# Two attention layers on one core: first head of the next batch among the output product, last batch out of the loop, one batch in the prologue of layer 1

**Profile.** How to read it: one execution, slowest core, us unless ns; L and a number is a source line. 1 busy time by engine, 2 the same in 40 slices (tenths; PEclk the granted TensorE clock), 3 DMA queues, 4 the chain that set the end, 5 groups by cost and what they waited for, 6 DMA issues and landing times.

```text
span 3025.0 us, 36755 instructions
## 1 busy us (share of the span) xinstructions
PE 2712.6 (90%) x12260; PEld 1647.1 (54%) x12260; DVE 2084.8 (69%) x3781; ACT 1293.1 (43%) x2307; POOL 359.5 (12%) x212
## 2 busy tenths in 40 slices
PE   4698998999989999899996578989999999999977
PEld 3576876788778877687775223323323233233234
DVE  3799876888758887578875576777677567557511
ACT  0132332333323333233333256664676556556641
POOL 2798002000020000200003000011001001001000
PEclk7799998999989999899998689998999999999998
DMA  8000303001030010200103324442223113113000
GB/s 255 8 14 7 137 11 112 8 3 40 11 112 4 7 40 11 108 8 7 40 11 132 117 79 113 113 102 47 79 57 76 31 41 75 31 45 70 16 20 10
DMA packets 129530, 167.00 MB, mean 55 GB/s; under 512 B 40006, under 2 KB 103307, under 8 KB 127568
## 3 DMA queue, kind: packets, MB, share of 16 engines
q1 hardware_dynamic: 128880, 164.68, 19.1%
q0 software_dynamic: 512, 0.53, 0.1%
HBM read 108.55 MB, written 60.56 MB: 56 GB/s over the span
## 4 chain that ended last, share of the span: by engine, by line
PE 76%; DVE 12%; DMA 3%; SPq 3%; issue 3%; ACT 2%; POOL 0%; DVEq 0%; ACTq 0%; POOLq 0%
PE ps L1018 8%; PE ps L992 7%; PE ps L1034 6%; PE ps L909 5%; DVE nmp L1531 3%; PE ps L804 3%; PE ps L775 3%; PE ps L776 3%; PE ps L761 3%; PE ps L805 3%; PE ps L792 3%; PE ps L806 3%; PE ps L796 3%; PE ps L808 3%; PE ps L807 3%; PE ps L794 3%
## 5 line engine op out<-in xcount | busy, mean ns | idle before, releaser
L1213 ACT ACTIVATE pe<-ps 128x512 f32<-128x512 f32 x1088 | 583.1, 600 | 355.9 <-PE ps L1034 352.8
L1531 DVE TENSOR_REDUCE nmp<-ps 128x1 f32<-128x401 f32 x1024 | 510.5, 567 | 272.4 <-PE ps L992 272.0
L1094 ACT ACTIVATE pt<-ps 128x512 f32<-128x512 f32 x416 | 248.8, 598 | 899.8 <-PE ps L796 837.9
L992 PE MATMUL ps<-ks,qs 96*128 96x401 bf16 (+1 forms) x1280 | 420.9, 357 | 52.3 <-DVE nm L1531 21.0
L1034 PE MATMUL ps<-qs,ks 104*128 104x512 bf16 x1088 | 407.2, 387 | 47.9 <-ACT pe L1213 36.4
L1352 DVE TENSOR_TENSOR acc<-acc,pt 128x512 f32<-128x512 f32 x384 | 279.2, 727 | 199.6 <-ACT ph L1095 192.1
L992 PEld LDWEIGHTS ps<-ks,qs 96*128 96x128 bf16 x1280 | 125.3, 98 | 355.0 <-DVE nmp L1531 198.9
L1354 DVE TENSOR_TENSOR pl<-pt,ph 128x512 fp32r<-128x512 f32 x416 | 300.9, 723 | 0.0
L1325 DVE TENSOR_REDUCE nmp<-ps 128x1 f32<-128x402 f32 x512 | 270.7, 569 | 8.1 <-PE ps L776 4.5
L1034 PEld LDWEIGHTS ps<-qs,ks 104*128 104x128 bf16 x1088 | 104.8, 98 | 267.0 <-ACT pe L1213 156.8
L1095 ACT ACTIVATE ph<-ps 128x512 fp32r<-128x512 f32 x416 | 246.3, 592 | 0.0
(11 more groups left out here) (215 smaller groups left out, 4239.2 us busy)
## 6 DMA issues: line engine op xcount, KB each, us to landing
ks<-stack_kx SPq DMA_DIRECT2D x64, 364.0 KB, 5.6
stack_kx<-stk SPq DMA_DIRECT2D x48, 416.0 KB
abuf<-scr_a SPq DMA_DIRECT2D x34, 256.0 KB, 2.6
rB<-rden_d SPq DMA_DIRECT2D x32, 256.0 KB, 4.6
ks<-stack_k SPq DMA_DIRECT2D x64, 112.0 KB, 2.5
vc<-values_x SPq DMA_DIRECT2D x16, 416.0 KB, 9.5
stack_q<-stg SPq DMA_DIRECT2D x48, 128.0 KB
stack_k<-stg SPq DMA_DIRECT2D x48, 128.0 KB
```

Of the source, the lines that this page charges most:

```text
L992: pe.matmul(bank(CHUNK_BANKS[slot % CHUNK_DEPTH], kn), qs[0:MROW, u % QSLOTS, i, span(P * q, P)], ks[0:MROW, key_slot(u, i), span(k0, kn)] ...
L1213: sc.activation(pe1[:, n % 8, :], ps[:, SCORE_BANKS[n % SCORE_DEPTH], :], ACT.Exp, scale=DH1 ** -0.5) \
L1531: dve.tensor_reduce(dst, ps[:, o, 0:m], AX.X, ALU.max, negate=True).then_inc(s["c_free"], 1)
```

**Starting point.**

| what | value |
|---|---|
| time, median of 3 runs | 3028.04 us (3020.81 to 3034.17) |
| the profiled execution | 3026.75 us, its span 3025.0 us |
| TensorE (PE) busy | 2712.6 us, 90% of the span |
| VectorE (DVE) busy | 2084.8 us, 69% |
| ScalarE (ACT) busy | 1293.1 us, 43% |
| GpSimd (POOL) busy | 359.5 us, 12% |
| chain that ended last | PE 76%, DVE 12%, DMA 3%, SPq 3%, issue 3%, ACT 2% |
| chunk maximum of layer 0 (L1325, 402 columns) | 512 of them, mean 569 ns |
| chunk maximum of a self unit (L1531, 512 columns) | 256 of them, mean 682 ns |

**Task.**

```python
# layer 0
Q, K, V = heads(img @ Wq), heads(ctx @ Wk), heads(ctx @ Wv)          # 8 heads of 256
attn = softmax(where(mask, Q @ K.T / sqrt(256), -inf))
x = layernorm((attn @ V) @ Wo + img) * gamma + beta
# layer 1; linear(x, w) = x @ fake_quant_w(w).T
x = cross_attn(ln1(x), ln1(x), q1, k1, v1, o1) + x                   # 16 heads of 16, over 512 rows
x = cross_attn(ln2(x), ctx,    q2, k2, v2, o2) + x                   # 16 heads of 16, over 1601 rows
h, g = split(linear(ln3(x), ff1) + b1)
x = linear(h * gelu(g), ff2) + b2 + x
```

**Modification.** It does four things. (1) The last batch of layer 0 is written out after the loop and no longer loads or splits a following batch. (2) The first head of the next batch (projection, splits, sixteen chunks, maximum rows) is moved from the batch's start to the end of the batch before: the projection goes ahead of the output product, and from step 20 of the product on, chunks go between its steps, two to three steps. (3) Of the 13 value tiles, 6 come before the eight key tiles and 7 behind them, and the values' second store goes behind the keys' stores; GpSimd's splits for the next batch wait for the first value tile instead of the last key tile. (4) In front of layer 1 only batch 0 is projected; batch 1 has its norm there, and its turns, projections and values are sides at the places 0 to 7 (units 0 and 1). The wait for the parked weights moves from unit 0 to the first side that reads them.

```diff
+V_FIRST = 6
+KV = [("v", n) for n in range(V_FIRST)] + [("k", n) for n in range(LOOP_TILES)] + [("v", n) for n in range(V_FIRST, KT)]
+KV_BANKS = (0, 1, 4, 5)
+FIRST_MAX = 20
...
-SELF_AT = {2: 0, 3: 12}
+SELF_AT = {1: -12, 2: 0, 3: 12}
+EARLY = {"a.t0": 0, "a.t1": 0, "a.q0": 1, "a.q1": 2, "a.k0": 3, "a.k1": 4, "a.v0": 6, "a.v1": 7}
...
-        PLACE[b, name] = BEFORE if p is None else p + d
+        PLACE[b, name] = BEFORE if p is None else EARLY[name] if b == 1 else p + d
...
# queue of SyncE, the end of a batch
+                store_values(0, V_FIRST)
                 for i in range(2):
                     sp.wait_ge(s["k_lo"], b * LOOP_TILES + 4 * i + 4)
...
+                store_values(V_FIRST, KT - V_FIRST)
                 sp.wait_ge(s["xr_ready"], b + 1 + 1)
                 settle(sp)
                 sp.dma_start(residual[bass.ds(b, 1)].rearrange("b p q d -> (b p) q d"), x0[:]).then_inc(s["xr_stored"], 16)
-                sp.wait_ge(s["xr_stored"], b * 16 + 16 + 16)
-                settle(sp)
-                load_x(following)
-
-            layer0_batch(0, True)
-            with sp.Fori(1, NB) as b:
-                layer0_batch(b, False)
+                if not last:
+                    sp.wait_ge(s["xr_stored"], b * 16 + 16 + 16)
+                    settle(sp)
+                    load_x(b + 1)
+
+            layer0_batch(0, True, False)
+            with sp.Fori(1, NB - 1) as b:
+                layer0_batch(b, False, False)
+            layer0_batch(NB - 1, False, True)
...
-            for n in range(4, 8):
-                store_stack(SPLITS[n])
...
# GpSimd
-            with pool.Fori(0, NB) as b:
-                pool.wait_ge(s["kp_done"], b * LOOP_TILES + LOOP_TILES)
+            with pool.Fori(0, NB - 1) as b:
+                pool.wait_ge(s["v_mm"], b * KT + 1)
...
# TensorE
+            def first_chunk(b, i):
+
+                q, c, use = i // 4, i % 4, 2 + i
+                if i == 0:
+                    pe.wait_ge(s["pads_ready"], 1)
+                    pe.wait_ge(s["ctx_hi"], b * 3 + 3)
+                    pe.wait_ge(s["ctx_mask"], b + 1)
+                    pe.wait_ge(s["w_free"], b * (H0 * W_HEAD) + 2)
+                if i == 1:
+                    pe.wait_ge(s["rec_done"], b * H0 + 1)
+                if use > 5:
+                    pe.wait_ge(s["w_free"], b * (H0 * W_HEAD) + use - 3)
+                o = bank(4 + use % 4, MC0)
+                pe.matmul(o, qa_hi[0][:, span(P * q, P)], cA_hi[:, span(MC0 * c, MC0)], start=True, stop=False)
+                pe.matmul(o, qmm[0][0:DB + 1, span(P * q, P)], cBm[0:DB + 1, span(MC0 * c, MC0)],
+                          start=False, stop=True).then_inc(s["w_full"], 1)
...
+                pe.wait_ge(s["v_evac"], b * KT + KT)
+                if not last:
+                    first_project(b + 1)
                 pe.wait_ge(s["ut_done"], b * H0 + H0 + 1)
+                sent = 0
                 for q in range(QT):
                     for d in range(BC):
                         mm = pe.matmul(ps[:, 2 + q // 2, span(D * (q % 2), D)], ut[:, d, span(P * q, P)], wb[:, d, :],
                                        start=(d == 0), stop=(d == BC - 1))
+                        n = BC * q + d - FIRST_MAX
+                        if not last and n >= 0:
+                            goal = min(4 * QT, (n + 1) * 2 // 3)
+                            for i in range(sent, goal):
+                                first_chunk(b + 1, i)
+                            sent = max(sent, goal)
                 mm.then_inc(s["o0_done"], 1)
-                pe.wait_ge(s["k_r"], b * LOOP_TILES + LOOP_TILES)
+                if not last:
+                    for i in range(sent, 4 * QT):
+                        first_chunk(b + 1, i)
+                    first_rows(b + 1)
...
                 elif what == "c.g":
+                    if name == "c.g0":
+                        pe.wait_ge(s["w_back"], 32)
                     project(key, w1, FF + P * int(name[3]))
...
             max_rows1(0)
-            pe.wait_ge(s["w_back"], 32)
             for u in range(NU):
                 unit(u)
...
# VectorE, the end of a batch
+                if not last:
+                    split_context_low(b + 1, rawA, rawB)
+                    dve.wait_ge(s["kx_stored"], b * KX_BATCH + KX_BATCH + 16)
+                    settle(dve)
+                    first_head(b + 1)
                 dve.wait_ge(s["o0_done"], b + 1)
                 dve.wait_ge(s["x_loaded"], b * 16 + 16)
                 dve.tensor_tensor(x0[:], x0[:], ps[:, 2:4, :].rearrange("p o (q d) -> p (o q) d", q=2), ALU.add) \
                    .then_inc(s["xr_ready"], 1)
...
# VectorE, before layer 1
-            for b in range(2):
-                for part in range(NORM_PARTS + 1):
-                    first_norm(b, part)
-                for part in range(NORM_PARTS):
-                    norm(b, "a", part)
-                rest((b, "a.q0"))
...
+            for part in range(NORM_PARTS + 1):
+                first_norm(0, part)
+            for part in range(NORM_PARTS):
+                norm(0, "a", part)
+            rest((0, "a.q0"))
...
+            for part in range(NORM_PARTS + 1):
+                first_norm(1, part)
+            for part in range(NORM_PARTS):
+                norm(1, "a", part)
             for n in range(chunks_of(0)):
                 chunk_maximum1(0, n)
             maxima1(0)
```

More of the change, by code:

```diff
@@ L372, in _, with layer0_batch @@
             load_a(1)
-            def layer0_batch(b, first):
+            def layer0_batch(b, first, last):
                 for h in range(2, H0):
@@ L391, in layer0_batch, with store_values @@
                     sp.wait_ge(s["cn_ready"], 2)
-                following = (b + 1) % NB
-                sp.wait_ge(s["ctx_hi"], b * 3 + 3)
-                settle(sp)
[L396 to L410, removed]
+                if not last:
+                    sp.wait_ge(s["ctx_hi"], b * 3 + 3)
+                    settle(sp)
+                    sp.wait_ge(s["ctx_lo"], b * 2 + 2)
+                    settle(sp)
+                    sp.wait_ge(s["ctx_mask"], b + 1)
+                    settle(sp)
+                    sp.wait_ge(s["keys_ready"], b * 3 + 3)
+                    settle(sp)
+                    load_context(b + 1, rawA, rawB)
+                    load_keys(b + 1, cnS)
+                    sp.wait_ge(s["w_full"], b * (H0 * W_HEAD) + (H0 - 2) * W_HEAD + 2)
+                    settle(sp)
+                    load_a(0)
+                    sp.wait_ge(s["w_full"], b * (H0 * W_HEAD) + (H0 - 1) * W_HEAD + 2)
+                    settle(sp)
+                    load_xt(b + 1)
+                    load_a(1)
                 vdst = values_x[bass.ds(b, 1)].rearrange("b p k d -> (b p) k d")
-                for k0, kn in ((0, 7), (7, 6)):
+                def store_values(k0, kn):
                     sp.wait_ge(s["v_evac"], b * KT + k0 + kn)
@@ L444, in _ @@
             sp.wait_ge(s["consts_stored"], 16 * 4 * NB * NG)
[L445 to L448, removed]
             sp.sem_inc(s["b_open"], 1)
@@ L713, in _ @@
                     for b, st in NORMS:
-                        if PLACE[b, st + ".t0"] == now:
+                        if PLACE[b, st + ".t0"] == now and (b, st) != (1, "a"):
                             add_bias(b, st)
@@ L747, in _, with first_project, first_rows, layer0_batch @@
             pe.wait_ge(s["ident_ready"], 1)
-            with pe.Fori(0, NB) as b:
+            def first_project(b):
+                pe.wait_ge(s["xt_loaded"], b * 16 + 16)
+                pe.wait_ge(s["a_loaded0"], b * (4 * 16) + 16)
+                for i in range(2):
+                    for k in range(2):
+                        mm = pe.matmul(bank(4 + i), abuf[0][:, k, span(P * i, P)], xT[:, k, :],
+                                       start=(k == 0), stop=(k == 1))
+                    mm.then_inc(s["w_full"], 1)
+            def first_chunk(b, i):
[13 more added lines that the diff above has]
+                          start=False, stop=True).then_inc(s["w_full"], 1)
+            def first_rows(b):
+                pe.wait_ge(s["ctx_lo"], b * 2 + 2)
+                pe.wait_ge(s["keys_ready"], b * 3 + 3)
+                pe.wait_ge(s["m_ready"], b * H0 + 1)
+                for q in range(QT):
+                    mm = pe.matmul(ps[DB:DB + 3, 6, span(P * q, P)], m3[:, q, :], identb[:],
+                                   start=True, stop=True)
+                mm.then_inc(s["w_full"], 1)
+            def layer0_batch(b, last):
                 def head_count(j, h, per):
@@ L833, in head @@
                     values(j, h, KT - 1)
[L835 to L843, removed]
                 pe.wait_ge(s["xr_ready"], b + 1)
-                max_rows(None, 0)
+                settle(pe)
                 with pe.Fori(0, H0 // 2 - 1) as j:
@@ L853, in _ @@
                 pe.wait_ge(s["quant_done"], 1)
[L854 to L867, removed]
-                    else:
```

(187 more changed lines are left out.)

**Outcome.** New time over old: 1.0087, so slower.

The changed kernel takes 3052.52 us (median, 3046.32 to 3057.1) where the kernel before took 3028.82 us beside it (3020.81 to 3034.17): the ratio is 1.0087, with a 95% interval of 1.0075 to 1.0099. It is slower by 0.9% (23.7 us by the medians); 3008 us were forecast, between 2988 and 3024.

A forecast was written before the change was run, and what follows sets the result against it. TensorE was taken as the busiest engine, standing still at two kinds of joint: between batches and between layers. The terms -34 + 14 + 0 = -20 us gave 3008 us, between 2988 and 3024.

The forecast's parts named there:

- the keys' stores land near 492: Joint between batches: moving seven value tiles behind the keys brings the last key store forward 4.0 us from 496.0.
- TensorE stands some 16 us in front of the first chunk with 26 steps still to do: Joint between batches: 22 of 48 product steps over near 479, then a 16 us stand; 11.3 us of steps left.
- scores near 516 instead of 512, though at a warmer clock, counted as 0 us a joint: Joint between batches: next head's scores start near 516, not 512; 0 us per joint, three times, 4 us either way.
- The warmer clock: Joint between batches: scores would start at a warmer clock, counted with their start near 516 as 0 us per joint.
- The joint between the layers: Before layer 1: unit 0 starts 34 us earlier, 14 us given back in units 0 and 1.
- The way to the other side: Three joints lose 6 us each, first units give back 25: +9 us, or 3037 us; slower had chance 0.07.

**Why the prediction was wrong.**

- **Main cause of the slowdown.** The changed kernel lost about 48 us at the three joints between batches of layer 0, to two parts of the change of nearly equal size. The output product was tied to the landing of the keys' stores: its last 26 of 48 steps stand behind the first score chunk, which needs that landing. With the product run whole before the chunks and all else as changed, the kernel took 3025.8 us instead of 3052.5. And GpSimd's splits for the next batch were moved onto the making of the keys: with their wait put back behind the last key tile, and all else as changed, it took 3027.5 us. With both it took 3002.7 us, 23 us less than the 3025.7 us of the kernel before beside it.
- **That the keys' stores land near 492.** This step failed. The forecast shifted the landing 4.0 us forward from 496.0 because seven value tiles moved behind the keys, and gave no price to GpSimd's earlier start, which stood in the same diff. The shift itself was about right: with the splits put back, the stores landed 3.1 us earlier than before, counted from the end of the heads. In the changed kernel VectorE's passes over the key tiles, 0.57 us each, took 2.49, 1.86 and 3.63 us beside the splits; the stores were issued 7 us later than with the splits put back, and landed at 502.2, 4.3 us later than before once the later end of the heads is taken off. The kernel before held a warning: one such pass took 4.51 us just when GpSimd's first operation ran.

```profile
467.77 4.51 DVE L1413 TENSOR_TENSOR stk<-kr,stk 128x400 bf16<-128x400 f32 x1
```

```profile
467.71 5.65 POOL L595 TENSOR_SCALAR cBm<-rawB 1x1601 fp32r<-1x1601 int32 x1 [109.95 <-PE ps L875]
```

  The rule behind it is in the Trainium skill, SBUF — State Buffer, section Who interferes with whom: a VectorE instruction with two inputs in on-chip memory contends with a GpSimd instruction that reads that memory. The trace agrees: the pass with two such inputs was stretched, the one that reads PSUM and a single such input kept its 0.56 us.
- **That TensorE stands some 16 us in front of the first chunk with 26 steps still to do.** The length came out, 15.7, 15.8 and 16.0 us, but by luck: the first 22 steps ended at 491.2 us and not near 479, and the landing came 10 us late as well. With GpSimd's splits put back, so without the delay that the forecast did not count, TensorE stood 8.7 us. What failed is the price put on the steps that are left, **scores near 516 instead of 512, though at a warmer clock, counted as 0 us a joint**. Steps kept behind a wait that sets the joint are paid there: from the first chunk to the maximum rows' end it took 20.8 us against 11.0, 9.8 us a joint, and with the product run whole before the chunks 11.6. The sum had 11.3 us for the steps, their pace at 2.4 GHz, and 5.5 for the chunks; they took 13.0 and 7.5, since the first of them ran at 1.2 GHz (a step took 0.85 us there and 0.43 later).
- **The warmer clock.** It did not come where it was counted. Busy time of each engine in stretches of the changed kernel (start and end, length, busy us and instructions by engine, granted clock, DMA share, GB/s):

```profile
504.00:508.00 4.00, 1.13 (x3) 1.12 (x4) 2.87 (x6) 0.00 (x0) 0.00 (x0) 0.50 0.00 0
508.00:512.00 4.00, 4.00 (x11) 3.40 (x11) 1.25 (x3) 0.00 (x0) 0.00 (x0) 0.50 0.00 0
...
520.00:524.00 4.00, 4.00 (x21) 3.70 (x20) 2.24 (x5) 0.00 (x0) 0.00 (x0) 1.00 0.02 4
524.00:528.00 4.00, 3.63 (x20) 2.85 (x19) 2.17 (x7) 0.00 (x0) 0.00 (x0) 1.00 0.00 0
528.00:532.00 4.00, 0.54 (x1) 0.50 (x2) 1.58 (x2) 0.00 (x0) 0.00 (x0) 0.80 0.34 137
532.00:536.00 4.00, 4.00 (x8) 2.33 (x7) 0.70 (x2) 1.09 (x2) 0.00 (x0) 0.50 0.51 157
```

  The clock was at 1.2 GHz when the chunks began, at 2.4 GHz while the later part of product and chunks ran, fell while TensorE stood 3.8 us behind the maximum rows, and the scores started at 1.2 GHz as they had before the change; the next projection took 5.1 us against 5.4.
- **A wait that the forecast left out.** From the end of the maximum rows to the first score it was 3.8 us instead of 0.8 at the first joint; no term of the sum stood for it. Moving the residual addition out of its way left 4.2 and 3.7 us at the two joints where the batch loop turns, and 0.8 us where the last batch follows unrolled, so at those two the gap goes with the turn and not with the addition. But a turn does not always show one: in the kernel before, the same loop turned directly behind the product, and the next projection follows the product's last step at once (0.0, 0.0 and 0.3 us at the three joints).

```profile
485.73 2.32 PE L880 MATMUL ps<-wb,ut 128*128 128x256 f32 x10
487.89 3.60 PE L761 MATMUL ps<-xT,abuf 128*128 128x512 f32 x8
```

  The Trainium skill, Runtime: NRT & Kernel Launch, section Instruction fetch mechanics, says that a taken branch to instructions that are not at hand has to fetch them first. No run here shows a fetch as such, so the cause of the gap stays open; shown is that it appears where the turn follows the short maximum rows and not where it follows 96 matmuls of the product.
- **The joint between the layers: right.** The forecast had unit 0 start 34 us earlier, 14 given back by the first units, 20 left. The traces show 36.8, 16.6 and 20.2 us. Put alone into the kernel before, where the load of a following batch's input stays, this part took 3015.2 us, a ratio of 0.9952 (0.9932 to 0.9971).
- **The way to the other side** was named with its mechanism (each joint loses to the stopped product) but at 6 us a joint. The stopped product cost 9 to 10, and the whole joint some 16, since GpSimd's part and the wait ahead of the scores were not in it.

**What to carry to other kernels.**

Work that has no part in a long wait belongs ahead of it: putting independent steps among the instructions that wait for a transfer pushed those steps behind the transfer here, and filled no gap. When a diff moves an off-path engine's work earlier, look at what else runs in its new place; a price of zero for an idle GpSimd held only while VectorE was not on the path beside it. Where a hardware loop turns may matter as well: behind a long run of queued matmuls the turn showed no gap, behind the short maximum rows 3.7 to 4.2 us. No run here moved the turn back with the rest as changed.

**What the runs showed of the hardware.**

- VectorE's subtraction with both inputs in on-chip memory, 400 columns, takes 0.57 us alone and up to 4.51 us beside GpSimd; the subtraction that takes one input from PSUM kept 0.56 us beside the same GpSimd operations.
- TensorE stands 3.7 to 4.2 us at a turn of the batch loop behind the maximum rows, 3.0 to 3.4 of it with every wait fulfilled that the profile shows; it stands 0.8 us where the same code follows without a turn. In the kernel before, where the turn follows the product, it stands 0.0 to 0.3 us.
- A product step (two matmuls, 256 columns) took 0.85 us while the granted clock was 0.50, and 0.43 us at 1.00.
